# Two fillings of the score banks per pass in place of three, with the orders of all engines written anew

## The chip, the cores and the metric

The kernel runs on one core of one Trainium2 chip. The time is the device time of one execution in microseconds. The core has five engines that work side by side and meet at semaphores: TensorE (PE, with PEld for its weight loads), VectorE (DVE), ScalarE (ACT), GpSimd (POOL) and SyncE (SP), which here only issues DMAs.

## The reference

The input is 32 sequences of 256 tokens with 128 features. Each token goes through a feed-forward block, an attention block and the same feed-forward block again; the layer norms have no weights except inside the attention block.

```python
x = x + 0.5 * ffn(layernorm(x))          # ffn: silu(gate) * up, then down; 384 hidden
x = x + block(layernorm(x))              # below
x = x + 0.5 * ffn(layernorm(x))

def block(x):
    h = layernorm(x) * norm1_w + norm1_b
    q, k, v = h @ wq.T, h @ wk.T, h @ wv.T           # 16 heads of 8, rotary on q and k
    s = q @ k.T / sqrt(8) + mask                      # 0 <= t - s < 125, else -inf
    x = x + (softmax(s) @ v) @ wo.T * ls1
    h2 = layernorm(x) * norm2_w + norm2_b
    return x + (gelu(h2 @ w1.T + b1) @ w2.T + b2) * ls2
```

## The kernel before

**Pairs.** Two sequences (512 tokens) make a pair; there are 16 pairs. A pair's work is cut into named steps: `stat`, `rs`, `lnx`, `lnT`, `lnh`, `lo` (a layer norm with its transpose, and the split of its result into two parts), `gate`, `up`, `tanh`, `sg`, `mul`, `down`, `res` (a feed-forward block), `qk`, `rot`, `add`, `blkq`, `blkk`, `v`, `vx`, `vdma` (queries, keys and values), `max`, `mx`, `nm`, `nmT`, `nmx` (the row maxima), `main`, `exp`, `pv`, `norm`, `wo`, `u2` (softmax and output), `w1`, `gelu`, `w2`, `x2` (the inner feed-forward), `load`, `store`.

**Orders.** Five tables, `PE_ORDER` to `SP_ORDER`, hold for each engine the list of steps of one round with a lag: in round `k` the engine does the step for pair `k - lag`. `walk` runs the list for every round, so an engine's instructions stand strictly in that order, and an engine waits at a step whose input is late even if the next step is ready. An engine's round is not tied to another engine's; semaphores alone join them.

**The SP queue.** `SP_ORDER` has three steps: `vdma` issues 16 small DMAs that place the values of a pair as blocks (`vblk`), `load` fetches `x_in`, `store` writes a result. Each waits, in the queue, for its semaphore: `load` of pair `i` for `res` of `ffn1` of pair `i - 2` (it frees the buffer, L281), `vdma` for `vx` of its pair, `store` for `res` of `ffn2` of its pair (L298). With the lags before, a round of SP is: `vdma` of pair `k - 3`, `load` of pair `k`, `store` of pair `k - 4`.

**PSUM.** Four banks, `bx` (X), hold scores; one, `bo` (O), the softmax sums; three, `D0` to `D2`, everything else, by the table `BANK`. A step on PE waits until the step that used its bank last has been read out (`bank_free`).

**Scores.** Each sequence is scored twice: the pass `max` gives row maxima, the pass `main` the exponentials. Both work over eight blocks of 32 tokens with a band of at most 156 columns. The blocks of a pass don't fit into the four banks of X at once (512 columns each, one bank for each of four groups of heads). So `MAX_UNITS` and `MAIN_UNITS` cut the eight blocks into units, and one unit is one filling: PE writes the mask (L531, L554) and adds the products (L536, L559, L564); then DVE reduces the whole filling (`mx`, L707) or ACT takes its exponential (`exp`, L440); then X is free for the next. Before, each pass has three units, so a pair fills X twelve times.

Of the kernel before, what the change touches and what calls it, by code (L numbers as in the profile page):

```python
# [34 lines left out]
MAX_UNITS = ((0, 1, 2), (3, 4, 5), (6, 7))  # L35
MAX_FROM = (0, 0, 0, 0, 4, 36, 68, 100)
MAX_WIDE = (96, 96, 96, 156, 156, 156, 156, 156)
MAIN_UNITS = ((0, 1, 2), (3, 4), (5, 6, 7))
MAIN_WIDE = tuple(min(BAND, T - BLK * b) for b in range(NB))
MAX_AT = tuple(sum(MAX_WIDE[:b]) for b in range(NB))  # L40
# [5 lines left out]
    (1, "qk", 1), (2, "main", 0, 1), (1, "qk", 2), (2, "nmT", 1), (0, "lnT", "ffn1"), (2, "main", 0, 2), (1, "qk", 3),  # L46
    (2, "main", 1, 0), (2, "pv", 0), (0, "gate", "ffn1", 0), (3, "lnT", "ffn2"), (2, "main", 1, 1), (0, "up", "ffn1", 0),
    (0, "gate", "ffn1", 1), (2, "main", 1, 2), (3, "gate", "ffn2", 0), (0, "gate", "ffn1", 2), (1, "max", 0, 0),
    (2, "pv", 1), (0, "up", "ffn1", 1), (3, "gate", "ffn2", 1), (3, "up", "ffn2", 0), (1, "max", 0, 1), (1, "v"),
    (0, "up", "ffn1", 2), (2, "wo"), (1, "max", 0, 2), (3, "gate", "ffn2", 2), (0, "down", "ffn1"), (3, "up", "ffn2", 1),  # L50
# [67 lines left out]
def build(nc, a):  # L118
    with ExitStack() as ctx:
# [658 lines left out]
```

## Time and profile before

| | |
|---|---|
| median of three runs | 960.46 us (952.69 to 960.6) |
| profiled execution, its own time | 959.92 us |
| its span, first to last instruction | 958.1 us |
| busy share PE, PEld, DVE, ACT, POOL | 87%, 71%, 63%, 47%, 44% |
| granted TensorE clock, mean | 0.934 |
| median time from issue to landing: `x_in`, `vblk`, `out_y` | 3.0, 1.8, 2.3 us |

The granted clock is the share of 2.4 GHz that TensorE was given; it has two levels, 1.00 (2.4 GHz) and 0.50 (1.2 GHz), and a stretch's mean lies between them. Busy time of PE counts pipelined matmuls whole, so a busy PE isn't a PE at its peak. Stretches below are cut at the start of L597 (`w2`), which PE does once in each of its rounds.

### The profile page before, as it was taken

The page shows a single profiled execution, that of the slowest core. Times are in us where ns is not written, and L with a number is a line of the kernel's source. Part 1 is how long each engine was busy: PE and PEld are TensorE (multiplying, and loading weights), DVE is VectorE, ACT ScalarE, POOL GpSimd, SP SyncE. Part 2 cuts the span into 40 slices and gives each one's busy share as a digit, 9 for nine tenths or more (in the row PEclk, how much of TensorE's full clock was granted, in tenths as well). Part 3 has the DMA queues.
Part 4 walks back from the last instruction along what each step waited for, and adds up shares of the span by engine and source line. Part 5 has one row for each costly group of instructions (what it writes and reads, how often), then busy time and mean ns, then how long its engine had stood idle before and what let it go on. Part 6 is the DMA issues. An engine that isn't in the chain of part 4 may idle for free.

```text
span 958.1 us, 30660 instructions
## 1 busy us (share of the span) xinstructions
PE 832.7 (87%) x12992; PEld 676.0 (71%) x12992; DVE 606.8 (63%) x1265; ACT 447.0 (47%) x720; POOL 423.9 (44%) x746
## 2 busy tenths in 40 slices
PE   2478899898998989899898989989898899998874
PEld 2356678686786868678686868768687777776753
DVE  5384758575674857567485755848575685957232
ACT  2215273636455363645536364453636447363431
POOL 5334463525454352546435254553526455362311
PEclk9788999999997999999798998999899999999887
DMA  3000100101000010100001010000101000000000
GB/s 132 11 17 9 24 2 2 35 3 35 3 20 17 2 35 2 35 3 21 16 2 35 3 35 3 19 19 2 34 2 35 3 18 8 16 11 18 9 12 11
DMA packets 55623, 17.20 MB, mean 18 GB/s; under 512 B 37696, under 2 KB 54848, under 8 KB 55488
## 3 DMA queue, kind: packets, MB, share of 16 engines
q1 hardware_dynamic: 55488, 15.25, 6.6%
q8 instruction: 104, 1.70, 0.7%
q14 instruction: 31, 0.25, 0.1%
HBM read 6.84 MB, written 4.19 MB: 12 GB/s over the span
## 4 chain that ended last, share of the span: by engine, by line
PE 60%; POOL 11%; issue 10%; DVE 7%; SPq 6%; ACT 4%; DMA 2%; POOLq 0%; ACTq 0%; DVEq 0%
PE bo L576 9%; PE D L506 9%; PE D L456 8%; PE D L458 6%; PE D L457 5%; SPq L295 5%; PE bx L564 5%; PE bx L536 5%; PE D L492 3%; DVE nm L707 3%; POOL u L356 3%; PE D L586 2%; PE bx L531 2%; PE bx L554 2%; PE D L521 2%
## 5 line engine op out<-in xcount | busy, mean ns | idle before, releaser
L707 DVE TENSOR_REDUCE nm<-bx 128x12 f32<-128x1152 f32 (+2 forms) x96 | 157.5, 1640 | 30.8 <-PE bx L536 30.5
L440 ACT ACTIVATE pT<-bx 128x1872 f32<-128x1872 f32 (+2 forms) x96 | 117.5, 1224 | 61.0 <-PE bx L564 60.7
L423 ACT ACTIVATE th<-D 128x512 f32<-128x512 f32 x96 | 54.5, 598 | 177.2 <-PE D L458 176.4
L321 POOL TENSOR_TENSOR minus_mean_gelu<-mv_gelu,minus_one 128x4 f32<-128x4 f32 x16 | 3.2, 201 | 228.1 <-DVE mv_gelu L645 228.1
L576 PE MATMUL bo<-pT,vblk 128*32 128x156 f32 (+4 forms) x2048 | 100.7, 275 | 0.0
L712 DVE RECIPROCAL rden<-bo 128x256 f32<-128x256 f32 x32 | 56.3, 1758 | 67.1 <-PE bo L576 67.1
L576 PE MATMUL bo<-pT,fconst 128*32 128x156 f32 (+4 forms) x2048 | 94.4, 268 | 0.0
L506 PE MATMUL D<-wdown,act 128*128 128x128 f32 x768 | 91.8, 276 | 1.9 <-DVE act L661 1.9
L506 PEld LDWEIGHTS D<-wdown,act 128*128 128x128 f32 x768 | 89.8, 193 | 4.1 <-DVE act L661 2.9
L564 PE MATMUL bx<-qT,kblk 32*128 32x156 f32 (+4 forms) x2048 | 92.6, 313 | 0.0
L536 PE MATMUL bx<-kT,qblk 32*128 32x156 f32 (+1 forms) x2048 | 79.9, 283 | 0.0
L564 PEld LDWEIGHTS bx<-qT,kblk 32*128 32x128 f32 x2048 | 79.5, 211 | 0.0
L661 DVE TENSOR_TENSOR act<-th,D 128x512 f32<-128x512 f32 x96 | 64.5, 684 | 20.6 <-PE D L458 20.0
L686 DVE TENSOR_TENSOR rot<-D,fconst 128x512 f32<-128x512 f32 x64 | 42.7, 681 | 53.7 <-PE D L458 53.7
L456 PE MATMUL D<-hT_attn,wqk 128*128 128x512 f32 x64 | 34.7, 542 | 47.2 <-DVE x L681 40.7
L637 DVE BATCH_NORM_STATS2 stats_ffn<-x_in 128x6 f32<-128x128 f32 x64 | 13.9, 280 | 95.9 <-DMA x_in<-in_x 95.9
L536 PEld LDWEIGHTS bx<-kT,qblk 32*128 32x128 f32 x2048 | 74.0, 187 | 0.0
L492 PE MATMUL D<-ident,xn 128*128 128x128 f32 x256 | 48.1, 319 | 29.8 <-ACT xn L396 29.6
L654 DVE SCALAR_TENSOR_TENSOR th<-th,D 128x512 f32<-128x512 f32 x96 | 61.5, 677 | 16.5 <-ACT th L423 16.3
L576 PEld LDWEIGHTS bo<-pT,vblk 128*32 128x32 f32 x2048 | 66.8, 138 | 6.6 <-issue 4.0
L346 POOL TENSOR_TENSOR hT_back<-full_back,hT_back 128x512 fp32r<-128x512 f32 x32 | 40.9, 1278 | 65.4 <-ACT hT_back L415 54.4
L364 POOL TENSOR_TENSOR qT<-rot 128x512 f32<-128x512 f32 x16 | 20.4, 1276 | 104.0 <-DVE rot L686 104.0
(131 smaller groups left out, 1921.1 us busy)
## 6 DMA issues: line engine op xcount, KB each, us to landing
x_in<-in_x SPq DMA_DIRECT2D x16, 256.0 KB, 3.0
vblk<-vn SPq DMA_DIRECT2D x256, 16.0 KB, 1.8
out_y<-x SPq DMA_DIRECT2D x16, 256.0 KB, 2.3
bconst<-in_bconst SPq DMA_DIRECT2D x1, 575.0 KB, 4.6
w<-in_w SPq DMA_DIRECT2D x2, 256.0 KB, 5.8
wqkv<-in_wqkv SPq DMA_DIRECT2D x1, 320.0 KB, 3.5
fconst<-in_fconst SPq DMA_DIRECT2D x1, 276.0 KB, 4.1
gate_i<-in_w_gate SPq DMA_DIRECT2D x1, 192.0 KB, 2.5
```

The costliest lines, as they stand in the source:

```text
L440: sc.activation(pT[w][:, :, at:at + wide], bxv[:, :, 0:wide], ACT.Exp, scale=HD ** -0.5).then_inc(exp_done.sem, 1)
L456: pe.matmul(to, still[0], moving[0], start=True, stop=False)
L458: return pe.matmul(to, still[0], moving[1], start=False, stop=True)
L492: mm = pe.transpose(to[:, t * P:(t + 1) * P], xn[SIDE[w]][:, t], ident[:])
L506: mm = pe.matmul(to[:, t * D:(t + 1) * D], act[SIDE[w]][:, n, t * P:(t + 1) * P], wdown[:, n], start=(n == 0), stop=(n == CH - 1))
L536: mm = pe.matmul(bxv[:, g, to:to + MAX_WIDE[b]], qblk[w][rows_of(g), b].rearrange("p j t -> p (j t)"), kT[par][rows_of(g), first:first + M ...
L564: mm = pe.matmul(bxv[:, g, to:to + n], kblk[w][rows_of(g), b].rearrange("p j t -> p (j t)"), qT[par][rows_of(g), w * T + b * BLK:w * T + b ...
L576: mm = pe.matmul(bo[rows_of(g), half * T + b * BLK:half * T + b * BLK + n], still, pT[w][:, g, at:at + n], start=(b == 0 and half == 0), s ...
L654: ve.scalar_tensor_tensor(t, t, 1.0, bd[BANK["gate", w, c]][:], ALU.add, ALU.mult).then_inc(sg_done[w].sem, 1)
L661: ve.tensor_tensor(act[SIDE[w]][:, c], th[SIDE[w]][:, (CH * par + c) % 2], bd[BANK["up", w, c]][:], ALU.mult)\
L707: ve.tensor_reduce(nm[w][:, blocks[0]:blocks[-1] + 1].rearrange("p b g -> p g b"), bxv[:, :, 0:wide].rearrange("p g (b c) -> p g b c", b=l ...
L712: ve.reciprocal(rden[:], bo[:, T:2 * T]).then_inc(rden_done.sem, 1)
```

## The change

The units become two for each pass: blocks 0 to 4 and 5 to 7 for the maxima, 0 to 2 and 3 to 7 for the exponentials. So that five blocks fit into 512 columns, the bands of the first blocks in the `max` pass are cut to 64, 64, 96 and 128 columns (`MAX_WIDE`): 976 columns in place of 1068 for each sequence and group of heads. One reduce needs blocks of one width, so `MAX_RUNS` splits the first filling's reduce into four. The five orders and the bank table are written anew. The lags of `vdma` and `store` go from 3 and 4 to 4 and 6. POOL gets a wait for the `rs` of the pair before, which its own queue has behind it.

```diff
-MAX_UNITS = ((0, 1, 2), (3, 4, 5), (6, 7))
+MAX_UNITS = ((0, 1, 2, 3, 4), (5, 6, 7))
+MAX_RUNS = (((0, 1), (2,), (3,), (4,)), ((5, 6, 7),))
-MAX_WIDE = (96, 96, 96, 156, 156, 156, 156, 156)
-MAIN_UNITS = ((0, 1, 2), (3, 4), (5, 6, 7))
+MAX_WIDE = (64, 64, 96, 128, 156, 156, 156, 156)
+MAIN_UNITS = ((0, 1, 2), (3, 4, 5, 6, 7))
...
 VE_ORDER = (
...
+    (5, "res", "ffn2"), (3, "mx", 1, 1), (3, "blkk", 1), (0, "stat", "ffn1"), (2, "rot", 0), (4, "x2"), (2, "rot", 1),
...
 SP_ORDER = (
-    (3, "vdma"), (0, "load"), (4, "store"),
+    (4, "vdma"), (0, "load"), (6, "store"),
 )
...
                     pool.wait_ge(xn_done[w].sem, xn_done[w].of(i - 2))
+                    pool.wait_ge(rs.sem, rs.of(i - 1))
...
-                    wide = sum(MAX_WIDE[b] for b in blocks)
-                    ve.tensor_reduce(nm[w][:, blocks[0]:blocks[-1] + 1].rearrange("p b g -> p g b"),
-                                     bxv[:, :, 0:wide].rearrange("p g (b c) -> p g b c", b=len(blocks)), AX.X, ALU.max)\
-                        .then_inc(mx_done.sem, 1)
+                    for run in MAX_RUNS[c]:
+                        at, wide = MAX_AT[run[0]] - MAX_AT[blocks[0]], MAX_WIDE[run[0]]
+                        ins = ve.tensor_reduce(nm[w][:, run[0]:run[-1] + 1].rearrange("p b g -> p g b"),
+                                               bxv[:, :, at:at + wide * len(run)].rearrange("p g (b c) -> p g b c", c=wide),
+                                               AX.X, ALU.max)
+                    ins.then_inc(mx_done.sem, 1)
```

Everywhere else counts of three fillings become counts of two (`3 * w + c` to `2 * w + c`).

**The SP queue.** These are its DMAs from the last of the weights on, before.

```order
L286 DMA w<-in_w 128x512 x2
L283 DMA x_in<-in_x 128x4x128 x2
L295 DMA vblk<-vn 32x4x32 x16
L283 DMA x_in<-in_x 128x4x128
L295 DMA vblk<-vn 32x4x32 x16
L283 DMA x_in<-in_x 128x4x128
L300 DMA out_y<-x 128x4x128
```

And these now.

```order
L284 DMA w<-in_w 128x512 x2
L281 DMA x_in<-in_x 128x4x128 x3
L293 DMA vblk<-vn 32x4x32 x16
L281 DMA x_in<-in_x 128x4x128
L293 DMA vblk<-vn 32x4x32 x16
L281 DMA x_in<-in_x 128x4x128
L293 DMA vblk<-vn 32x4x32 x16
L281 DMA x_in<-in_x 128x4x128
L298 DMA out_y<-x 128x4x128
```

Counting the load of pair 0 ahead of the weights, the first store stood behind the load of pair 4 and now stands behind that of pair 6, so a store is two rounds older when it comes up; a pair's `vblk` moved back by one load.

**VectorE around the statistics of `x_in`.** One stretch of a round before, from `res` of `ffn2` (L671), which releases the store, to `x2` (L681).

```order
L671 TENSOR_TENSOR x<-x,D 128x512
L707 TENSOR_REDUCE nm<-bx 128x4x3
L698 TENSOR_SCALAR kblk<-kT,fconst 128x8x32 x4
L707 TENSOR_REDUCE nm<-bx 128x4x2
L698 TENSOR_SCALAR kblk<-kT,fconst 128x8x32 x4
L637 BN_STATS stats_ffn<-x_in 128x6 x4
L645 BN_AGGR mv_ffn<-stats_ffn 128x2 x4
L681 TENSOR_TENSOR x<-x1b,D 128x512
```

The same stretch now, from the first filling's reduces of the second sequence on.

```order
L707 TENSOR_REDUCE nm<-bx 128x4x2
L707 TENSOR_REDUCE nm<-bx 128x4 x3
L697 TENSOR_SCALAR kblk<-kT,fconst 128x8x32 x4
L670 TENSOR_TENSOR x<-x,D 128x512
L707 TENSOR_REDUCE nm<-bx 128x4x3
L697 TENSOR_SCALAR kblk<-kT,fconst 128x8x32 x4
L636 BN_STATS stats_ffn<-x_in 128x6 x4
L644 BN_AGGR mv_ffn<-stats_ffn 128x2 x4
L685 TENSOR_TENSOR rot<-D,fconst 128x512
L680 TENSOR_TENSOR x<-x1b,D 128x512
```

The statistics still follow close on `res` of `ffn2`. `res` of `ffn1` (L667), which releases the load, stands ahead of everything shown here, in the same round of this list.

**ScalarE around the gelu.** Before, from the gelu layer norm (`lnh`, L418) on; L432 is `nmx`, L396 the attention's `lnx`.

```order
L418 ACTIVATE full_back<-D,cols 128x512
L418 ACTIVATE hT_back<-D,cols 128x512
L445 ACT_TABLE_LOAD
L445 ACTIVATE act<-D,cols 128x512 x2
L432 ACTIVATE nmT<-D 128x256
L396 ACTIVATE xn<-x,shift_attn,lnr 128x128 x4
L445 ACTIVATE act<-D,cols 128x512 x2
```

And now.

```order
L431 ACTIVATE nmT<-D 128x256
L417 ACTIVATE full_back<-D,cols 128x512
L417 ACTIVATE hT_back<-D,cols 128x512
L395 ACTIVATE xn<-x,shift_attn,lnr 128x128 x4
L444 ACT_TABLE_LOAD
L444 ACTIVATE act<-D,cols 128x512 x4
```

The attention's `lnx` moved ahead of all four gelus, and `nmx` ahead of `lnh`.

## Rows read from the trace of the kernel before

**Rows 1.** First line of the page.

```profile
span 958.1 us, 30660 instructions
```

**Rows 2.** Busy time by stretch, cut at each `w2`; share of clock after PEclk.

```profile
0.00:123.60 123.60, 77.97 (x1055) 60.45 (x1056) 72.89 (x162) 38.25 (x66) 50.94 (x95) 0.88 0.13 38
123.60:173.90 50.30, 48.64 (x815) 40.09 (x813) 37.09 (x77) 27.59 (x45) 26.20 (x47) 1.00 0.04 10
173.90:229.50 55.60, 50.34 (x814) 41.22 (x813) 37.15 (x78) 27.77 (x45) 26.02 (x47) 0.97 0.07 16
...
677.20:734.30 57.10, 53.07 (x815) 43.07 (x813) 37.16 (x78) 27.88 (x45) 26.07 (x47) 0.91 0.07 15
734.30:789.90 55.60, 50.27 (x813) 41.11 (x813) 37.39 (x78) 27.77 (x45) 26.00 (x47) 0.97 0.07 17
789.90:840.30 50.40, 48.86 (x815) 40.25 (x813) 36.55 (x70) 27.72 (x45) 24.50 (x43) 1.00 0.06 12
840.30:885.90 45.60, 41.15 (x763) 33.45 (x762) 31.13 (x55) 22.61 (x32) 19.16 (x31) 1.00 0.07 14
885.90:929.50 43.60, 35.50 (x546) 28.34 (x543) 12.97 (x30) 20.28 (x28) 13.81 (x22) 0.84 0.05 11
```

**Rows 3.** Waits of the whole run: us in total, times, longest.

```profile
DVE stats_ffn L637 <- DMA x_in<-in_x: 95.9, 13, 8.6
PE D L456 <- DVE x L681: 40.7, 11, 4.0
```

**Rows 4.** Timeline of the SP queue, 500 to 520 us: start, duration, what.

```profile
502.10 0.39 SPq L300 DMA_DIRECT2D out_y<-x  x1
502.58 10.70 SPq L295 DMA_DIRECT2D vblk<-vn  x16
513.40 0.52 SPq L283 DMA_DIRECT2D x_in<-in_x  x1
```

**Rows 5.** Timeline of DVE in the same stretch; idle before, releaser in brackets.

```profile
501.38 0.69 DVE L671 TENSOR_TENSOR x<-x,D 128x512 f32<-128x512 f32 x1 [0.26 <-PE D L506]
...
516.49 0.87 DVE L637 BATCH_NORM_STATS2 stats_ffn<-x_in 128x6 f32<-128x128 f32 x4 [7.85 <-DMA x_in<-in_x]
```

**Rows 6.** Busy time of the stretch behind one such wait of PE.

```profile
461.00:471.24 10.24, 9.43 (x114) 6.93 (x118) 5.58 (x17) 4.30 (x9) 8.05 (x14) 0.50 0.01 3
```

**Rows 7.** Timeline of PE within 789.9 to 840.3 us.

```profile
805.39 0.47 PE L456 MATMUL D<-hT_ffn,wgate 128*128 128x512 f32 x1 [0.96 <-POOL hT_ffn L346]
...
811.73 0.30 PE L531 MATMUL bx<-bconst 32*128 32x288 bf16 x4
811.87 0.81 PE L536 MATMUL bx<-kT,qblk 32*128 32x96 f32 x24
...
818.34 0.38 PE L531 MATMUL bx<-bconst 32*128 32x468 bf16 x4
818.54 0.96 PE L536 MATMUL bx<-kT,qblk 32*128 32x156 f32 x24
...
835.88 0.31 PE L531 MATMUL bx<-bconst 32*128 32x312 bf16 x4 [0.35 <-DVE nm L707]
```

**Rows 8.** Timeline of DVE in the same stretch: two reduces.

```profile
812.82 1.36 DVE L707 TENSOR_REDUCE nm<-bx 128x12 f32<-128x1152 f32 x1 [1.28 <-PE bx L536]
...
819.59 2.11 DVE L707 TENSOR_REDUCE nm<-bx 128x12 f32<-128x1872 f32 x1
```

**Rows 9.** Timeline of POOL: first and last of the nine instructions of `rs` for the attention.

```profile
501.54 0.20 POOL L321 TENSOR_TENSOR minus_mean_attn<-mv_attn,minus_one 128x4 f32<-128x4 f32 x1
...
505.56 0.20 POOL L343 TENSOR_TENSOR shift_attn<-minus_mean_attn,lnr 128x4 f32<-128x4 f32 x1
```

**Rows 10.** Timeline of ACT around the gelu, 789.9 to 840.3 us.

```profile
834.61 1.28 ACT L445 ACT_TABLE_LOAD   x1 [3.19 <-PE D L458]
...
837.33 1.64 ACT L396 ACTIVATE xn<-x,shift_attn,lnr 128x128 f32<-128x128 f32 x4
```

**Rows 11.** Wait of PE for X, 0 to 123.6 us: us in total, times, longest.

```profile
PE bx L531 <- DVE nm L707: 4.3, 4, 1.9
```

More of the change, by code:

```diff
@@ L45 @@
 PE_ORDER = (
[L46 to L50, printed above, removed]
@@ L51 @@
-    (3, "up", "ffn2", 2), (1, "max", 1, 0), (2, "lnT", "gelu"), (3, "down", "ffn2"), (1, "max", 1, 1), (2, "w1", 0),
-    (1, "nmT", 0), (2, "w1", 1), (1, "max", 1, 2), (2, "w1", 2), (2, "w1", 3), (1, "main", 0, 0), (0, "lnT", "attn"),
-    (2, "w2"), (0, "qk", 0),
[7 rows of a table added]
 )
 VE_ORDER = (
[3 rows of a table removed]
-    (3, "blkk", 0), (3, "mx", 1, 2), (3, "blkk", 1), (0, "stat", "ffn1"), (4, "x2"), (2, "rot", 0), (2, "rot", 1),
+    (5, "res", "ffn2"), (3, "mx", 1, 1), (3, "blkk", 1), (0, "stat", "ffn1"), (2, "rot", 0), (4, "x2"), (2, "rot", 1),
@@ L60 @@
     (4, "stat", "ffn2"), (2, "rot", 2), (2, "rot", 3), (2, "blkq", 0), (3, "norm", 0), (1, "sg", "ffn1", 0),
-    (1, "mul", "ffn1", 0), (2, "blkq", 1), (2, "mx", 0, 0), (1, "sg", "ffn1", 1), (1, "sg", "ffn1", 2),
-    (4, "sg", "ffn2", 0),
[4 rows of a table added]
 )
 SC_ORDER = (
-    (3, "lnx", "gelu"), (3, "lnh", "gelu"), (3, "gelu", 0), (3, "gelu", 1), (2, "nmx", 0), (1, "lnx", "attn"),
-    (3, "gelu", 2), (3, "gelu", 3), (1, "lnh", "attn"), (2, "exp", 0, 0), (0, "lnx", "ffn1"), (2, "exp", 0, 1),
-    (2, "nmx", 1), (2, "exp", 0, 2), (3, "lnx", "ffn2"), (0, "lnh", "ffn1"), (2, "exp", 1, 0), (0, "tanh", "ffn1", 0),
@@ L68 @@
-    (3, "lnh", "ffn2"), (2, "exp", 1, 1), (2, "exp", 1, 2), (3, "tanh", "ffn2", 0), (0, "tanh", "ffn1", 1),
-    (0, "tanh", "ffn1", 2), (3, "tanh", "ffn2", 1), (1, "vx"), (3, "tanh", "ffn2", 2),
+    (0, "lnx", "ffn1"), (2, "exp", 0, 1), (0, "lnh", "ffn1"), (2, "exp", 1, 0), (0, "tanh", "ffn1", 0),
+    (0, "tanh", "ffn1", 1), (2, "exp", 1, 1), (3, "lnx", "ffn2"), (0, "tanh", "ffn1", 2), (3, "lnh", "ffn2"), (1, "vx"),
+    (3, "tanh", "ffn2", 0), (3, "tanh", "ffn2", 1), (3, "tanh", "ffn2", 2), (2, "lnx", "gelu"), (1, "nmx", 0),
@@ L70 @@
+    (2, "lnh", "gelu"), (0, "lnx", "attn"), (2, "gelu", 0), (2, "gelu", 1), (2, "gelu", 2), (2, "gelu", 3),
+    (0, "lnh", "attn"), (1, "exp", 0, 0), (1, "nmx", 1),
 )
 POOL_ORDER = (
-    (2, "nm", 0), (0, "rs", "ffn1"), (3, "lo", "gelu"), (1, "rs", "attn"), (2, "nm", 1), (3, "ux"), (1, "lo", "attn"),
-    (1, "add", 0), (3, "rs", "ffn2"), (2, "uu"), (0, "lo", "ffn1"), (3, "lo", "ffn2"), (1, "add", 1), (2, "rs", "gelu"),
+    (3, "uu"), (0, "rs", "ffn1"), (4, "lo", "ffn2"), (2, "nm", 0), (3, "rs", "gelu"), (1, "rs", "attn"), (3, "lo", "gelu"),
@@ L74 @@
+    (3, "ux"), (2, "nm", 1), (1, "lo", "attn"), (1, "add", 0), (0, "lo", "ffn1"), (1, "add", 1), (3, "rs", "ffn2"),
 )
 SP_ORDER = (
-    (3, "vdma"), (0, "load"), (4, "store"),
+    (4, "vdma"), (0, "load"), (6, "store"),
 )
 BANK = {
[9 rows of a table removed]
[8 rows of a table added]
 }
@@ L239, in build @@
         vblk_done = count("vblk_done", 16 * 16)
-        max_full = count("max_full", 6)
-        mx_done = count("mx_done", 6)
+        max_full = count("max_full", 4)
+        mx_done = count("mx_done", 4)
         nm_done = count("nm_done", 2 * 5)
@@ L244, in build @@
         nmt_done = count("nmt_done", 2)
-        main_full = count("main_full", 6)
-        exp_done = count("exp_done", 6)
+        main_full = count("main_full", 4)
+        exp_done = count("exp_done", 4)
         pv_done = count("pv_done", 2)
@@ L366, in part @@
                     n = 5 * w
-                    pool.wait_ge(mx_done.sem, mx_done.of(i, 3 * w + 3))
+                    pool.wait_ge(mx_done.sem, mx_done.of(i, 2 * w + 2))
                     pool.wait_ge(nmt_full.sem, nmt_full.of(i - 1, w + 1))
@@ L429, in part @@
                 elif name == "nmx":
-                    sc.wait_ge(main_full.sem, main_full.of(i - 1, 3 * w + 3))
+                    sc.wait_ge(main_full.sem, main_full.of(i - 1, 2 * w + 2))
                     sc.wait_ge(nmt_full.sem, nmt_full.of(i, w + 1))
@@ L438, in part @@
                     sc.wait_ge(pv_done.sem, pv_done.of(i - 1, w + 1))
-                    sc.wait_ge(main_full.sem, main_full.of(i, 3 * w + c + 1))
+                    sc.wait_ge(main_full.sem, main_full.of(i, 2 * w + c + 1))
                     sc.activation(pT[w][:, :, at:at + wide], bxv[:, :, 0:wide], ACT.Exp, scale=HD ** -0.5).then_inc(exp_done.sem, 1)
@@ L466, in _ @@
                 "v": lambda i: (vn_done.sem, vn_done.of(i)),
-                "max": lambda i, s, n: (mx_done.sem, mx_done.of(i, 3 * s + n + 1)),
+                "max": lambda i, s, n: (mx_done.sem, mx_done.of(i, 2 * s + n + 1)),
                 "nmT": lambda i, s: (nmt_done.sem, nmt_done.of(i, s + 1)),
-                "main": lambda i, s, n: (exp_done.sem, exp_done.of(i, 3 * s + n + 1)),
+                "main": lambda i, s, n: (exp_done.sem, exp_done.of(i, 2 * s + n + 1)),
                 "pv": lambda i, s: (ot_done.sem, ot_done.of(i, s + 1)),
@@ L569, in part @@
                     pe.wait_ge(vblk_done.sem, vblk_done.of(i))
-                    pe.wait_ge(exp_done.sem, exp_done.of(i, 3 * w + 3))
+                    pe.wait_ge(exp_done.sem, exp_done.of(i, 2 * w + 2))
                     for b in range(NB):
@@ L691, in part @@
                     if name == "blkq":
-                        ve.wait_ge(max_full.sem, max_full.of(i - 1, 3 * w + 3))
+                        ve.wait_ge(max_full.sem, max_full.of(i - 1, 2 * w + 2))
                         ve.wait_ge(r_done.sem, r_done.of(i, 1))
                     else:
-                        ve.wait_ge(main_full.sem, main_full.of(i - 1, 3 * w + 3))
+                        ve.wait_ge(main_full.sem, main_full.of(i - 1, 2 * w + 2))
                         ve.wait_ge(r_done.sem, r_done.of(i, 2))
@@ L704, in part @@
                         ve.wait_ge(nm_done.sem, nm_done.of(i - 1, 5 * w + 1))
-                    ve.wait_ge(max_full.sem, max_full.of(i, 3 * w + c + 1))
-                    wide = sum(MAX_WIDE[b] for b in blocks)
-                    ve.tensor_reduce(nm[w][:, blocks[0]:blocks[-1] + 1].rearrange("p b g -> p g b"),
-                                     bxv[:, :, 0:wide].rearrange("p g (b c) -> p g b c", b=len(blocks)), AX.X, ALU.max)\
-                        .then_inc(mx_done.sem, 1)
+                    ve.wait_ge(max_full.sem, max_full.of(i, 2 * w + c + 1))
+                    for run in MAX_RUNS[c]:
[4 more added lines that the diff above has]
+                    ins.then_inc(mx_done.sem, 1)
                 elif name == "norm":
```

31 rows, old and new, of tables (BANK, PE_ORDER, VE_ORDER) are left out of this document.

## The prediction, made before the changed kernel was run

> **What bounds the kernel now.** I read the page first. Its busy shares name PE as the fullest engine but not what holds the other eighth of the span of 958.1 us [rows 1]. So I cut the span at every `w2` of PE and let the view by stretches show each round [rows 2]. The reader is to see three kinds. Eleven rounds, from 173.9 to 789.9 us, take 616.0 us together, 56.0 each, at a clock of 0.91 to 0.97. Two rounds, the one before them and the one after, take 50.3 and 50.4 us at a clock of 1.00, and PE runs as many matmuls in them (815, 814, 815). The rest is a head of 123.6 us, two draining rounds of 45.6 and 43.6, and a tail of 28.6. So the full work of a round fits into 50.35 us, and eleven rounds lose 5.7 us each to something that the other two lack.
>
> The list of waits names it [rows 3]. DVE waited 95.9 us for the load of `x_in`, some 8 us a time, and PE waited 40.7 us, eleven times, for the `x2` that stands next on DVE. The SP queue and DVE, read side by side, show the ring [rows 4, 5]. `res` of `ffn2` ends at 502.07; only then may the store go (502.10); behind it in the same queue stand the sixteen block transfers, 10.70 us of issuing; behind those the load, issued at 513.40 and landed at 516.49. DVE has little in between and sits idle for 7.85 us. Then come the statistics, `x2`, and PE. The round waits on a queue's order, for data that are needed a whole round later.
>
> The wait costs twice. In the last row on this, 10.24 us directly behind such a wait of PE ran at a clock of 0.50, that is at 1.2 GHz [rows 6]: half of that, 5.1 us, is lost. Rounds at a mean clock of 0.97 lose less, 0.03 of 55.6 or 1.7 us [rows 2].
>
> **The change part by part.**
>
> *The SP queue.* The store now belongs to a pair two rounds older, whose `res` ended over a round ago, so the store doesn't wait and nothing queues behind it. The load waits for `res` of `ffn1`, which stands in DVE's list ahead of five reduces, eight `kblk` products and more before the statistics want the data. It needs 3.1 us from issue to landing [rows 4, 5]. The two longest things in between, the reduces of a first filling and of a second (2.5 and 2.1 us, worked out below), cover that alone. The sixteen transfers come after the load of the round before and a store, and their lag grew by a round, so they are issued (10.70 us) while nothing waits for the load. Who waits for them is `pv`. From `down` of `ffn1` to `pv` stand 25 of PE's 41 steps of a round, by their number an estimate of 30 us; `res`, load, store, transfers and landing need about 0.7 + 0.5 + 0.4 + 10.7 + 1.8 = 14.1 (the last from the page's table of landings). `x2` also waits for a store, issued right behind the load; it lands with it, under the same cover. So the wait of 8 us goes, PE's wait on `x2` goes, and with them the half clock. Price: eleven rounds fall to the undisturbed 50.35, 616.0 - 553.9 = 62.1 us.
>
> *The clock.* In the undisturbed rounds PE waited up to 0.96 us at a time and handed X over twelve times, and the clock stayed at 1.00 [rows 2, 7]. So I take 1.00 for the new rounds and lose nothing there. The Trainium skill (TensorE: Matmul & The Clock Gate, section "A second HAM failure mode: psum-queue depth-cycling") speaks against that: a PE that cycles through PSUM banks and idles briefly between groups can swing between the two clocks. By the row a round stands at 48.5 us, as summed below; by the rule alone it would be 53.6, one half-clock stretch more, as in the second rival. The trace so far sides with the row: twelve handovers a round did not do it.
>
> *Two fillings for three.* PE: a maxima pass had mask steps of 0.14 (811.73 to 811.87), 0.20 (818.34 to 818.54) and one of the smaller kind, 0.48 in all; it will have two of the larger kind, about 0.42: 0.12 for two sequences [rows 7]. The number of products stays at 32 a pass; their columns go from 1068 to 976. Twelve products (24 records) of 96 columns take 0.81, of 156 columns 0.96: 0.15 for 180 columns, so 92 columns are 0.08, or 0.15 for two sequences. The exponentials keep their columns. Four changes from one kind of work to another fall away; no row prices one. Bounds: 0 and 0.2 each (the whole mask step of a filling). I take the middle, 0.1, rounded up for the four mask issues of `main`, 0.5 in all.
>
> DVE: two reduces give 0.75 us for 720 more elements and 0.16 fixed [rows 8]. The first filling now has 2032 elements in four reduces: 2.12 + 4 x 0.16 = 2.8, some 0.3 less where they overlap, so 2.5; the second takes 2.11. Together that is no more than the three reduces before, and DVE is busy for 37 of a round's 50 us [rows 2]: cost nothing, covered by DVE's own idle time. If that cover went, it would be 0.1 us a round. ACT: two fixed parts fewer per sequence; ACT is busy for 28 us a round: nothing.
>
> *The new order.* It removes PE's waits of the undisturbed round (0.96 for `hT_ffn`, 0.35 for the reduce of the unit that no longer exists, 1.31 in all) [rows 7], since ACT no longer does the `lnx` of `ffn2` ahead of the `lnh` of `ffn1` that PE waited for, and X has fewer handovers. It adds one: the fourth `w1` wants the bank of the first, which a gelu must read after a table load of 1.28 us [rows 10], while PE has two other `w1` to do. Bounds 0 and 1.3; I take 0.2, near the lower end, for the order before has the same load at this place, and the two waits above are PE's only ones in that round. Where waits of this size remain that no row shows, the end of the range has them.
>
> *POOL's added wait* is for its own earlier work in the same queue: nothing.
>
> Sum for one round: 50.35 - 1.31 - 0.12 - 0.15 - 0.5 + 0.2 = 48.5 us. Ends: 47.6 (no gelu wait, the larger price of a change, 0.3 of small stretches gone as well) and 50.1 (only the masks and columns gained). Thirteen rounds: 716.7 to 630.5, so 86.2 us less. Head: PE waits there 4.3 us for reduces that release X [rows 11]; with two handovers for three I take all of it, 4.3, ends 0 and 10 (its clock is 0.88, so some half clock may go too). The two draining rounds do without one block each and get 1.5 each, 3.0, ends 0 and 6. Tail: 0. Span 958.1 - 93.5 = 864.6; the profiled execution was 1.8 above its span (959.92), and 0.5 below the median of the runs. **Forecast: 866 us.**
>
> **The rivals.**
>
> *New waits of the old size.* The order was made from durations; what it doesn't know (engines that slow each other) turns into waits of one to three us in total. For: banks D0 to D2 are handed over without slack at the gelu. Against: PE waited 1.31 us in a round of the old order. A round of 50.4 to 52 gives 13 x 51.2 = 665.6, that is 51.1 less than now, and with head and drain about 902.
>
> *The clock falls once in every round.* One wait of over three us would do it, as `x2` shows now, or many short stops: 48.5 + 5.1 = 53.6, thirteen rounds 696.8, 20 us less, about 933 with head and drain. For: eleven rounds have such a stretch now. Against: the two rounds at 1.00. The many short stops are what the Trainium skill (TensorE: Matmul & The Clock Gate, the section named above) describes.
>
> *The ring is not opened.* Some wait holds SP before the load as now, say `vdma` for a late `vx`, and a round stays near 55.6: about 951 to 959, no change. Against: `vx` of that pair is a round older than before.
>
> *Slower.* ACT's `lnx` of the attention (1.64 us) moved ahead of the gelus, into ACT's wait of 3.19 us for PE, and leaves 1.55 [rows 10]. It needs POOL's nine instructions of `rs`, 4.2 us, which start after DVE's statistics and behind POOL's other work [rows 9]. If `rs` comes later than 1.55 us, every gelu does, then the banks of `w1`, and PE stands. From about 4.6 us late PE stands for 3 us and the half clock follows: 48.5 + 3 + 5.1 = 56.6, more than the 55.1 of the mean of the thirteen; at 58 a round the kernel takes about 990. For: the chain is the tightest in the new order. Against: POOL is busy for 26 us of a round [rows 2].
>
> **How the numbers follow.** Chances: forecast 0.73, waits of the old size 0.12, clock 0.07, ring not opened 0.05, slower 0.03. The time is the forecast's. Its own ends are 13 x 47.6 with the larger gains of head and drain, 846, and 13 x 50.1 with none, 894. The range is 843 to 902: it holds nearly all of the first case and reaches to the middle of the second, and leaves about a fifth out. Runs of this kernel lie within about 1% (952.69 to 960.6), so a change under 1% can't be told from none. Faster by over 1% are the first three cases, 0.92; within 1% is the fourth, 0.05; slower the last, 0.03.
>
> **What would show it.** Right: DVE's wait for `x_in` under 1 us a round; a load on SP well ahead of its statistics; PE's wait on `x2` gone; a clock of 1.00 in every full round; rounds of 48 to 49 us between two `w2`. Wrong: rounds of 48.5 that still hold half-clock stretches; a new releaser at the head of PE's waits (a gelu, or POOL's `rs` behind it); `vblk` as a releaser of `pv`. The gain of the fillings alone should be small, 1 us a round; if the refills turn out to carry more than the queue, my split is wrong even if the sum holds.

## The result, and the profile after

The changed kernel takes 871.33 us (median of four runs, 868.68 to 874.15) against 957.61 us (952.69 to 960.6) for the kernel before: a ratio of 0.9104, 95% interval 0.9049 to 0.9159. The forecast was 866. The profiled execution took 874.15 us, its span is 872.4.

The first line of its page answers to [rows 1].

```profile
span 872.4 us, 30085 instructions
```

The view by stretches, cut at each `w2` (now L596), answers to [rows 2]: length, then busy time of PE, PEld, DVE, ACT and POOL, then the granted clock.

```profile
0.00:121.10 121.10, 77.95 (x1030) 63.42 (x1030) 74.65 (x175) 39.10 (x66) 52.68 (x96) 0.86 0.14 38
121.10:169.90 48.80, 47.73 (x800) 40.20 (x796) 37.43 (x78) 27.66 (x44) 25.86 (x46) 1.00 0.06 13
169.90:218.70 48.80, 47.72 (x801) 40.23 (x797) 37.95 (x83) 27.73 (x44) 25.96 (x47) 1.00 0.08 19
...
608.70:657.40 48.70, 47.63 (x800) 40.18 (x796) 37.95 (x83) 27.62 (x44) 25.97 (x47) 1.00 0.10 24
706.20:754.90 48.70, 47.63 (x800) 40.19 (x796) 36.70 (x74) 27.61 (x44) 24.25 (x42) 1.00 0.06 13
754.90:800.90 46.00, 41.91 (x750) 34.22 (x746) 31.38 (x59) 21.00 (x29) 19.46 (x32) 0.96 0.07 14
800.90:842.30 41.40, 32.44 (x539) 27.26 (x535) 12.76 (x29) 19.75 (x26) 12.26 (x20) 0.92 0.03 8
842.30:872.40 30.10, 16.56 (x78) 14.03 (x78) 6.66 (x16) 4.52 (x9) 2.89 (x5) 0.77 0.03 10
```

The two kinds of round are gone. All thirteen full rounds, 121.1 to 754.9 us, take 633.8 us together, 48.75 each, at full clock. Before they took 716.7.

The list of waits answers to [rows 3]: us in total, times, longest.

```profile
ACT L444 <- PE D L457: 32.3, 16, 3.5
...
PE D L455 <- DVE x L670: 7.7, 14, 0.7
...
PE D L505 <- DVE act L660: 7.5, 16, 1.6
...
DVE stats_ffn L636 <- DMA x_in<-in_x: 5.6, 2, 4.1
```

DVE's wait for the load fell from 95.9 us in thirteen waits to 5.6 in two. PE's wait on `x2` is not in the list any more. In its place stands a small one, on `res` of `ffn2` (L670).

The SP queue of one round answers to [rows 4].

```profile
642.02 0.37 SPq L281 DMA_DIRECT2D x_in<-in_x  x1
642.49 0.45 SPq L298 DMA_DIRECT2D out_y<-x  x1
643.03 11.23 SPq L293 DMA_DIRECT2D vblk<-vn  x16
```

And VectorE in that round, from `res` of `ffn1` on, answers to [rows 5] and [rows 8].

```profile
641.30 0.69 DVE L667 TENSOR_TENSOR x<-x_in,D 128x512 f32<-128x512 f32 x1 [0.48 <-PE D L505]
...
647.49 2.46 DVE L707 TENSOR_REDUCE nm<-bx 128x8 f32<-128x512 f32 x4
649.87 2.66 DVE L697 TENSOR_SCALAR kblk<-kT,fconst 128x256 f32<-128x256 f32 x4
652.45 0.67 DVE L670 TENSOR_TENSOR x<-x,D 128x512 f32<-128x512 f32 x1
653.05 2.10 DVE L707 TENSOR_REDUCE nm<-bx 128x12 f32<-128x1872 f32 x1
...
656.63 0.86 DVE L636 BATCH_NORM_STATS2 stats_ffn<-x_in 128x6 f32<-128x128 f32 x4
```

`res` of `ffn1` ends at 641.99 and the load is issued at 642.02; the statistics start 14.6 us later, without a wait. The store is issued right behind the load, for an old result. The sixteen transfers follow when nobody waits for the load.

TensorE in that round answers to [rows 7]: both fillings of sequence 1's maxima, and its longest wait.

```profile
644.34 0.39 PE L530 MATMUL bx<-bconst 32*128 32x508 bf16 x4
644.56 1.33 PE L535 MATMUL bx<-kT,qblk 32*128 32x64 f32 x40
...
647.72 2.92 PE L505 MATMUL D<-wdown,act 128*128 128x128 f32 x24 [0.31 <-DVE act L660]
650.57 0.38 PE L530 MATMUL bx<-bconst 32*128 32x468 bf16 x4
650.78 0.96 PE L535 MATMUL bx<-kT,qblk 32*128 32x156 f32 x24
...
652.24 0.40 PE L457 MATMUL D<-hT_back,w 128*128 128x512 f32 x1
653.18 0.50 PE L455 MATMUL D<-hT_back,w 128*128 128x512 f32 x1 [0.54 <-DVE x L670]
```

The second `w1` (653.18) wants a bank that `res` of `ffn2` reads, and that step stands behind the `kblk` of 2.66 us on DVE.

### The profile page after: what moved, and what is told of

Read it like the earlier page. It is cut to its first block and busy times, and to the rows that moved or that the text cites. A ratio compares the mean times of both kernels' runs of the same rounds, so it can differ in the third digit from the quotient of the medians.

```text
span 872.4 us, 30085 instructions
## 1 busy us (share of the span) xinstructions
PE 788.6 (90%) x12736; PEld 661.8 (76%) x12736; DVE 616.0 (71%) x1329; ACT 444.2 (51%) x688; POOL 422.8 (48%) x746
## 5 line engine op out<-in xcount | busy, mean ns | idle before, releaser
L707 DVE TENSOR_REDUCE nm<-bx 128x8 f32<-128x512 f32 (+4 forms) x160 | 146.0, 962 | 6.1 <-PE bx L535 6.1
L439 ACT ACTIVATE pT<-bx 128x1872 f32<-128x1872 f32 x64 | 111.8, 1747 | 62.1 <-PE bx L563 61.9
L422 ACT ACTIVATE th<-D 128x512 f32<-128x512 f32 x96 | 57.1, 595 | 128.4 <-PE D L457 123.5
L563 PE MATMUL bx<-qT,kblk 32*128 32x156 f32 (+4 forms) x2048 | 77.5, 290 | 0.0
L535 PE MATMUL bx<-kT,qblk 32*128 32x156 f32 (+3 forms) x2048 | 74.9, 285 | 0.0
L491 PE MATMUL D<-ident,xn 128*128 128x128 f32 x256 | 41.7, 288 | 32.7 <-ACT xn L395 32.7
L563 PEld LDWEIGHTS bx<-qT,kblk 32*128 32x128 f32 x2048 | 69.2, 192 | 0.0
L697 DVE TENSOR_SCALAR kblk<-kT,fconst 128x256 f32<-128x256 f32 x128 | 66.8, 581 | 0.0
L596 PE MATMUL D<-w,act 128*128 128x128 f32 x512 | 63.0, 283 | 0.9 <-ACT act L444 0.9
L596 PEld LDWEIGHTS D<-w,act 128*128 128x128 f32 x512 | 60.0, 196 | 3.7 <-issue 2.5
```

Of the source, the lines that this page charges most:

```text
L422: sc.activation(th[SIDE[w]][:, (CH * par + c) % 2], bd[BANK["gate", w, c]][:], ACT.Tanh, scale=0.5)\
L439: sc.activation(pT[w][:, :, at:at + wide], bxv[:, :, 0:wide], ACT.Exp, scale=HD ** -0.5).then_inc(exp_done.sem, 1)
L535: mm = pe.matmul(bxv[:, g, to:to + MAX_WIDE[b]], qblk[w][rows_of(g), b].rearrange("p j t -> p (j t)"), kT[par][rows_of(g), first:first + M ...
L563: mm = pe.matmul(bxv[:, g, to:to + n], kblk[w][rows_of(g), b].rearrange("p j t -> p (j t)"), qT[par][rows_of(g), w * T + b * BLK:w * T + b ...
L596: mm = pe.matmul(to[:, t * D:(t + 1) * D], act[BACK][:, n, t * P:(t + 1) * P], w2[:, n], start=(n == 0), stop=(n == CF - 1))
L697: ins = ve.tensor_scalar(to[w][:, :, j], src[par][:, w * T:(w + 1) * T].rearrange("p (b t) -> p b t", b=NB), head_rows[:, j:j + 1], None, ...
```

## The experiments

Two theories stood against each other after the result. By the first, the SP queue carried the gain, some 62 of 83 us in the full rounds, and fillings and orders the rest. By the second, the fillings carried it: each one saved takes a hand-over of X off TensorE.

**The new queue alone**, in the kernel before:

```diff
-    (3, "vdma"), (0, "load"), (4, "store"),
+    (4, "vdma"), (0, "load"), (6, "store"),
```

> The kernel before, with the lags of the SP queue alone changed (transfers 3 to 4, store 4 to 6); twelve fillings, old orders. If the store's place in the queue is what cost the eleven rounds, each falls from 56.0 to the undisturbed 50.35: 62 us less, about 896 us, with DVE's wait for x_in under 1 us a round and a clock of 1.00 in the full rounds. If the two fillings and the new orders of PE, DVE and ACT carry the gain, this stays within 10 us of before, 948 or more.

Measured: 896.82 us (895.27 to 898.08), ratio 0.937, 0.9345 to 0.9394. One of its full rounds in the view by stretches:

```profile
630.30:680.60 50.30, 48.78 (x814) 40.18 (x813) 37.68 (x79) 27.69 (x45) 26.00 (x47) 1.00 0.08 18
```

Its thirteen rounds take 654.9 us (between the `w2` at 126.4 and 781.3), 61.8 less than before, at full clock. That was forecast as 62.1. Put in first, the queue is worth 61.8 of the 82.9 us that the full rounds gained, and the rest of the change 21.1.

**One lag alone.** Of the two lags in that line, the store's is enough by itself, and one round of it:

```diff
-    (3, "vdma"), (0, "load"), (4, "store"),
+    (3, "vdma"), (0, "load"), (5, "store"),
```

> The kernel before, with the lag of the store alone going from 4 to 5; the transfers keep theirs. If it is the store's wait for a fresh result that holds transfers and load behind it, one round is enough: the same 896 us as with both lags changed. If the transfers' own lag matters (10.7 us of issuing ahead of each load), it stays above 930 us.

Measured: 895.93 us (894.52 to 898.9), ratio 0.9365, 0.9337 to 0.9393; its thirteen rounds take 654.8 us, as with both lags (654.9). So the cause is a store that waits at the head of a queue, for a `res` that just ends; how old it is beyond that, and the place of `vblk` besides, add nothing. The lag of `vdma` was not changed by itself.

**The old queue in the changed kernel.**

```diff
-    (4, "vdma"), (0, "load"), (6, "store"),
+    (3, "vdma"), (0, "load"), (4, "store"),
```

> The changed kernel with the old lags of the SP queue (transfers 3, store 4); two fillings and all other orders as changed. Queue theory: the store again waits for res of ffn2, which ends at 653.1 us in the changed kernel's round; 0.4 of store, 11.2 of transfers and 3.1 of load later the statistics start at 668 in place of 656.6. DVE stands for 11 us, PE for about 5 (the next rot frees the bank of lnT), and the half clock costs 1.7 to 5.1 more: rounds of 56 to 59 us in place of 48.75, 950 to 988 us. If the fillings and orders carry the gain, it stays under 890 us.

Measured: 950.03 us (948.84 to 953.29), ratio 0.9926, 0.9904 to 0.9949. Its waits show the ring again.

```profile
DVE stats_ffn L636 <- DMA x_in<-in_x: 129.2, 14, 12.0
...
PE D L491 <- DVE rot L685: 55.0, 11, 5.8
```

Eleven rounds take 55.9 us each (168.7 to 783.7), as long as the 56.0 before. With this queue the orders and the fillings save next to nothing in these rounds: the round lasts as long as the ring, and what PE saves it spends in a longer wait, now at another place. Put in last, on top of orders and fillings, the queue is therefore worth more than 61.8: all thirteen rounds take 712.5 us here and 633.8 in the changed kernel, 78.7 less.

**Filling PE's wait.** The prediction said that the wait costs twice, since the clock is halved behind it. Here, in the kernel before, PE does fourteen products ahead of the one that waits for `x2`; their results are never read.

```diff
+                if name == "qk" and w == 2 and 3 <= i <= 13:
+                    pe.wait_ge(ot_done.sem, ot_done.of(i - 2, 2))
+                    for n in range(14):
+                        pe.matmul(bo[:], wqk2[0][:, 0:P], hT["attn"][0][:], start=True, stop=True, skip_group_check=True)
                 pe.wait_ge(*bank_free
```

> The kernel before, with 14 matmuls of 512 columns (0.23 us each, 3.2 us, their result is never read) put ahead of the step of PE that waits for x2, in the eleven rounds with that wait, so that PE is busy where it stood. The ring of store, transfers, load, statistics and x2 is untouched. If the half clock behind the wait lies on the ring, the round loses it: the half-clock stretches of the eleven rounds add up to 68 us, half of that, 34 us, is lost time, so 924 to 935 us at a clock of 1.00. If the slower PE work lies beside other waits of the ring, the time stays within 5 us of before, or grows by what the added matmuls overrun.

Measured: 956.84 us (954.05 to 964.91, ten runs), ratio 1.001, 0.9986 to 1.0033: no change. The eleven stalled rounds as one stretch, first in the kernel before:

```profile
173.90:789.90 616.00, 565.20 (x8934) 461.31 (x8933) 409.54 (x858) 306.06 (x495) 286.38 (x507) 0.94 0.07 16
```

and with PE's wait filled:

```profile
176.60:792.10 615.50, 584.08 (x9087) 476.88 (x9087) 409.37 (x858) 307.44 (x495) 287.13 (x507) 0.99 0.07 16
```

The mean clock rose from 0.94 to 0.99 (the granted clock was 0.50 for 68 us of these rounds before, and for 17 us here), and the rounds gained 0.5 us. The trace shows where it went. In the kernel before, in a round with the shorter half-clock stretch, the products behind the wait run slowly (0.63 for one of 0.40), and then PE waits once more. First the step on DVE that PE waits for:

```profile
238.66 0.66 DVE L681 TENSOR_TENSOR x<-x1b,D 128x512 f32<-128x512 f32 x1
```

and PE behind it:

```profile
239.37 0.79 PE L456 MATMUL D<-hT_attn,wqk 128*128 128x512 f32 x1 [3.74 <-DVE x L681]
239.97 0.63 PE L457 MATMUL D<-hT_attn,wqk 128*128 128x512 f32 x1
...
249.97 0.47 PE L456 MATMUL D<-hT_ffn,wgate 128*128 128x512 f32 x1 [0.77 <-POOL hT_ffn L346]
```

From `x2` to the first `gate` it is 11.31 us. What that `gate` waits for is the end of a chain on GpSimd, which starts behind a `rot` of DVE and runs without a gap; its first and last instruction:

```profile
240.60 1.27 POOL L364 TENSOR_TENSOR qT<-rot 128x512 f32<-128x512 f32 x1 [8.04 <-DVE rot L686]
...
248.56 1.27 POOL L346 TENSOR_TENSOR hT_ffn<-full_ffn,hT_ffn 128x512 fp32r<-128x512 f32 x1
```

In the experiment PE ran at full speed there; the first row is `x2` on DVE:

```profile
522.37 0.66 DVE L685 TENSOR_TENSOR x<-x1b,D 128x512 f32<-128x512 f32 x1
...
519.44 3.53 PE L490 MATMUL bo<-hT_attn,wqk 128*128 128x512 f32 x14
523.08 0.50 PE L456 MATMUL D<-hT_attn,wqk 128*128 128x512 f32 x1
...
533.75 0.47 PE L456 MATMUL D<-hT_ffn,wgate 128*128 128x512 f32 x1 [1.89 <-POOL hT_ffn L346]
...
537.24 0.63 PE L457 MATMUL D<-hT_ffn,wup 128*128 128x512 f32 x1
```

From `x2` to `gate` it is now 11.38 us, and the wait for POOL grew from 0.77 to 1.89. POOL's chain sets that stretch, not TensorE. Only in the kernel before's four or five rounds with a half-clock stretch of 7 to 10 us ([rows 6] is one of those) did the `gate` come later than in its others, by up to 1.9 us, 7.7 us in all.

The experiment won these back and lost them elsewhere: in five of its eleven rounds a half-clock stretch came later, behind `pv`, as the last row shows (0.63 again), where nothing covers it. These five rounds take 57.0 us on average. The other six have no half clock at all and still take 55.1, 4.75 more than an undisturbed round: that is the ring alone. The half clock costs up to 1.9 us a round where it is not covered, and next to nothing where POOL covers it.

The Trainium skill (TensorE: Matmul & The Clock Gate, section "HAM oscillation — how this bites in real kernels") counts the wall time lost as half of the time at the low clock. An estimate by that rule, half of the 51 us by which that time fell, is a gain of 26 us in this experiment; the measurement decides, and it is 0.5 in these rounds.

**Two fillings back to three, for the exponentials**, in the changed kernel:

```diff
-MAIN_UNITS = ((0, 1, 2), (3, 4, 5, 6, 7))
+MAIN_UNITS = ((0, 1, 2), (3, 4), (5, 6, 7))
...
-    (2, "main", 0, 1), (1, "qk", 1), (0, "lnT", "ffn1"), (1, "qk", 2),
+    (2, "main", 0, 1), (1, "qk", 1), (0, "lnT", "ffn1"), (2, "main", 0, 2), (1, "qk", 2),
...
-    (0, "up", "ffn1", 0), (0, "gate", "ffn1", 2),
+    (0, "up", "ffn1", 0), (0, "gate", "ffn1", 2), (2, "main", 1, 2),
```

> The changed kernel with one of its two passes cut back: the exponentials' scores are filled three times a sequence again (blocks 0-2, 3-4, 5-7), the maxima's stay at two; the queue order and all else stay. A refill's price in the changed kernel is read from its trace: 3.04 us for two fillings of this pass against 3.20 us for three before, so 0.16 us a sequence, 0.3 us a round. Theory (the queue carries the gain, a filling saved is worth its own overhead): rounds of 49.0 to 49.4 us, +4 to +8 us in all, 875 to 880 us, the clock stays 1.00 in the full rounds. Rival (the fillings carry the gain: each saved one takes a whole hand-over of the bank between two engines off TensorE, 1 us or more): two more a round cost 2 us or more, so 897 us or more.

Measured: 883.45 us (881.65 to 883.65), ratio 0.9227, 0.9199 to 0.9255. A round:

```profile
617.10:666.70 49.60, 48.49 (x809) 40.45 (x805) 37.99 (x83) 27.91 (x46) 26.01 (x46) 1.00 0.10 23
```

It is 0.85 us longer, and PE's busy time grew by 0.86 (48.49 for 47.63): no new wait in the list, and 0.43 us a filling, where the first theory's range ended at about 0.3 and the rival's began at 1. Both missed, the first by far less. Counted from the start of one step to the start of the next, the filling that was cut in two takes 0.89 and 0.96 us in place of 1.69, so 0.16 of the 0.43 are its own. The rest lies on the steps beside it: a `gate` and an `up` that took 0.70 each take 0.79 and 0.80 with a filling between them, and the transposes of `lnT` 0.64 in place of 0.35, a short wait for X among them. (ACT's `exp` steps are split to match; the maxima stay as they are. Other places for these fillings were not tried.)

**Three fillings for the maxima**, with the new, narrower bands:

```diff
-MAX_UNITS = ((0, 1, 2, 3, 4), (5, 6, 7))
+MAX_UNITS = ((0, 1, 2), (3, 4), (5, 6, 7))
...
-    (2, "pv", 1), (3, "lnT", "ffn2"), (1, "max", 0, 1), (1, "v"), (2, "wo"),
+    (2, "pv", 1), (1, "max", 0, 1), (3, "lnT", "ffn2"), (1, "v"), (1, "max", 0, 2), (2, "wo"),
...
-    (2, "lnT", "gelu"), (1, "nmT", 0), (3, "down", "ffn2"), (1, "max", 1, 1),
+    (2, "lnT", "gelu"), (1, "max", 1, 1), (1, "nmT", 0), (3, "down", "ffn2"), (1, "max", 1, 2),
```

> The changed kernel with the other pass cut back: the maxima's scores are filled three times a sequence (blocks 0-2, 3-4, 5-7) with the changed kernel's narrow mask widths, the exponentials' stay at two. By the traces two fillings of this pass take 2.58 us of TensorE against 2.88 us for three before. Theory (a filling saved is worth its overhead): 0.3 us a sequence, 0.6 us a round, +5 to +10 us with a short wait for the third reduce, 876 to 882 us, clock 1.00 in the full rounds. Rival (a saved filling takes a whole hand-over off TensorE): 2 us a round or more, 897 us or more.

Measured: 915.99 us (909.51 to 917.29), ratio 0.9558, 0.9514 to 0.9601, which is the rival's number. A round by stretches:

```profile
636.60:688.10 51.50, 48.00 (x809) 40.20 (x805) 36.53 (x82) 27.76 (x44) 26.06 (x46) 1.00 0.10 22
```

And PE's waits in that round: us, times, longest.

```profile
PE bx L530 <- DVE nm L707: 1.4, 1, 1.4
PE D L520 <- ACT hT_back L414: 1.2, 1, 1.2
PE D L455 <- ACT act L444: 0.7, 1, 0.7
PE D L455 <- DVE x L667: 0.2, 1, 0.2
```

PE is busy for only 0.37 us more than in the changed kernel, and idle for 3.5 instead of 1.07. Two of the waits are of the places that I had given the fillings: one was refilled while DVE still reduced it (1.4), and `v` (L520) had lost the filling that covered its wait for ACT (1.2).

**The same three fillings at other places.** That left open whether a third filling costs a hand-over wherever it stands.

```diff
-    (1, "v"), (1, "max", 0, 2), (2, "wo"),
+    (1, "max", 0, 2), (1, "v"), (2, "wo"),
...
-    (1, "max", 1, 1), (1, "nmT", 0), (3, "down", "ffn2"), (1, "max", 1, 2), (2, "w1", 0), (2, "w1", 1),
+    (1, "nmT", 0), (1, "max", 1, 1), (3, "down", "ffn2"), (2, "w1", 0), (1, "max", 1, 2), (2, "w1", 1),
...
-    (4, "mul", "ffn2", 2), (2, "mx", 1, 0), (2, "mx", 1, 1), (2, "blkk", 0),
+    (2, "mx", 1, 0), (4, "mul", "ffn2", 2), (2, "blkk", 0), (2, "mx", 1, 1),
```

> Again the changed kernel with the maxima's scores in three fillings, as in the run that took 916 us, but with other places for them: TensorE has the whole `down` or the transposes between two fillings, not a product of 0.2 to 0.9 us, and `w1` 0 stands ahead of the last one; VectorE takes the first reduce of sequence 1 one place earlier and the spread of k for sequence 0 between the first two. In the run before TensorE was idle 3.5 us a round against 1.07 in the changed kernel and busy 48.00 against 47.63. Theory (a third filling costs its own 0.2 us on TensorE, and the rest was the place): rounds of 48.8 to 49.4 us, 872 to 882 us. Rival (the hand-over of the one score bank costs TensorE over 1 us for each filling wherever it stands): rounds of 50.5 us or more, 895 us or more.

Measured: 880.56 us (879.77 to 881.79), ratio 0.918, 0.9145 to 0.9214.

```profile
616.60:665.50 48.90, 47.68 (x809) 40.17 (x805) 36.36 (x83) 27.98 (x44) 26.04 (x46) 1.00 0.10 24
```

The round is 48.92 us, 0.17 more than with two fillings; of the 9 us of the whole, about 6 came in the head, whose first `w2` starts at 127.2 instead of 121.1. The amount of work is the same as in the run before, and 2.5 us a round, 32 us in thirteen, were the place. As a number the rival falls. But 0.17 is not the price of two fillings, for it is a net of two things. In the first sequence the third filling does take a hand-over of X off TensorE, about as the rival says:

```profile
643.42 0.38 PE L532 MATMUL bx<-bconst 32*128 32x468 bf16 x4 [0.95 <-DVE nm L709]
```

By starts, the stretch from that sequence's first filling to `wo` is 1.15 us longer than in the changed kernel. In the second sequence the stretch from its first filling to the last `w1` is 0.95 us shorter: `w1` 0, which now stands ahead of the last filling, takes the wait for `res` of `ffn2` away, 0.8 us over the four `w1`. That gain has nothing to do with a third filling; the last run below has it with two. So "wherever it stands" is refuted by the second sequence alone.

**`res` of `ffn2` ahead of `kblk`**, in the changed kernel:

```diff
-    (5, "res", "ffn2"), (3, "mx", 1, 1), (3, "blkk", 1),
+    (3, "mx", 1, 1), (3, "blkk", 1),
...
-    (2, "mx", 1, 0), (2, "blkk", 0),
+    (2, "mx", 1, 0), (4, "res", "ffn2"), (2, "blkk", 0),
```

> The changed kernel with one step moved on VectorE: the last residual addition of the second feed-forward part (0.6 us) goes ahead of the spread of k for sequence 0 (2.66 us), behind which it stood. In the changed kernel's trace TensorE waits 0.54 us a round for that addition before the second product of the GELU part. Theory (the wait is on the path): rounds of 48.2 to 48.5 us, 3 to 7 us less, 864 to 868 us. Rival (the bank is free earlier, but TensorE then waits as long for the GELU of the step before or the spread of k comes too late): rounds of 48.7 to 48.8 us, 870 to 873 us.

Measured: 870.19 us (868.8 to 871.84), ratio 0.9093, 0.9059 to 0.9127; its rounds are 48.73 against 48.75. PE's waits of one round:

```profile
PE D L455 <- ACT act L444: 0.7, 1, 0.7
PE D L505 <- DVE act L660: 0.3, 1, 0.3
```

The wait on `res` is gone, and a slightly longer one on the gelu stands in its place: the very one that the prediction had priced, at the fourth `w1`. The rival holds. In the changed kernel this wait was covered by the other.

**Other banks.** The same move, and besides it fourteen of PE's steps in other banks and four of its steps moved by one or two places:

```diff
-    (3, "up", "ffn2", 1), (1, "max", 1, 0), (3, "up", "ffn2", 2), (2, "lnT", "gelu"), (1, "nmT", 0),
-    (3, "down", "ffn2"), (1, "max", 1, 1), (2, "w1", 0), (2, "w1", 1),
+    (1, "max", 1, 0), (3, "up", "ffn2", 2), (1, "nmT", 0), (2, "lnT", "gelu"),
+    (3, "down", "ffn2"), (2, "w1", 0), (1, "max", 1, 1), (2, "w1", 1),
...
-    ("w1", 3): "D0", ("lnT", "gelu"): "D2", ("down", "ffn2"): "D1", ("w1", 0): "D0", ("w1", 1): "D1",
+    ("w1", 3): "D1", ("lnT", "gelu"): "D0", ("down", "ffn2"): "D2", ("w1", 0): "D1", ("w1", 1): "D0",
...
```

(Of the banks five of the fourteen are shown, gathered from several lines. `up` of `ffn2` 1 now stands two steps earlier and `qk` 1 directly behind `qk` 0.)

> The changed kernel with the residual addition moved as in the run before it, and with other banks for fourteen of TensorE's products and four of its steps moved by one place, chosen so that a bank's reader is done before the bank's next writer comes. Two fillings, queue order and all amounts of work are the same. TensorE's waits for banks in a full round of the changed kernel add up to 0.85 us at two places; its instructions alone are busy for 47.7 of 48.75 us. Theory (what is left in a round is TensorE's own work and these waits): rounds of 47.7 to 48.2 us, 860 to 866 us in all. Rival (new hand-overs wait in their turn, as the changed kernel's did at another place than forecast): 48.5 us or more, 868 us or more.

Measured: 855.61 us (853.23 to 857.9), ratio 0.894, 0.8904 to 0.8976, faster than either kernel and below the range that I had given. A round:

```profile
596.10:643.30 47.20, 46.95 (x801) 40.09 (x797) 37.99 (x83) 28.11 (x44) 26.06 (x46) 1.00 0.10 24
```

It is 1.56 us shorter than the changed kernel's, though that one's two listed waits added up to 0.85, and the 0.31 of them at `down`, which waits there for its own input (`act`), are still 0.2 here. The rest was in its busy time, 47.63 against 46.95. By starts, 0.82 of the 1.56 lie at the four `w1`, 0.44 at `up` and `gate` of `ffn2`, and most of the rest between the first sequence's last maxima filling and `wo`; part of it are delays, part steps of one kind that now follow each other. A wait shows smaller in the idle column than it costs: between the last two rows on TensorE of the changed kernel above, 0.94 us pass from start to start (652.24 to 653.18), where an undelayed product follows after 0.23. So 0.71 are lost and 0.54 are shown as idle, because the first row's 0.40 counts as busy to its end. A delay under some 0.2 us shows as no idle time at all; whoever looks for such ones compares starts.

## Why the prediction held

**The ring** was right, in cause and size. The queue's new lags, alone in the kernel before, are worth 61.8 us in the full rounds (forecast 62.1), and the store's place alone does it. The load's cover was 14.6 us where 3.1 are needed. That `vblk` has time until `pv` held too: no wait of `pv` for it is in the trace.

**The clock** was right in the sum: all thirteen rounds ran at 1.00. The rule of the Trainium skill that I had weighed against it (TensorE: Matmul & The Clock Gate, section "A second HAM failure mode: psum-queue depth-cycling") did not come true here: X is filled eight times a round and the banks D0 to D2 thirty-one times, with waits of up to 0.7 us, and the clock is 1.00 for 634 us.

**"The wait costs twice" was wrong.** It stood ahead of the sum, which didn't need it, since I took the undisturbed rounds whole; but it would have priced two of the rivals too high. The experiment that filled PE's wait shows that the half clock lay beside POOL's chain: of the 62 us that eleven stalled rounds lost, it was 1.9 us at most in four or five rounds, so under 10, and the rest was the ring, which takes 55.1 us a round at full clock too.

**The fillings** were forecast at 0.77 us a round (masks 0.12, columns 0.15, change-overs 0.5). From start to start, the second sequence's maxima now take 1.48 and 1.10 us, 2.58 in all, where its three fillings in the undisturbed round took 0.87, 1.10 and 0.77, 2.74 in all; a sequence's exponentials take 3.04 for 3.20. That is 0.16 for each, so 0.32 a round for the maxima, near the 0.27 of masks and columns, and 0.32 for the exponentials, which I had left in the rounding of the change-overs: this term was mis-sized. A change-over has no clean price from these runs: the exponentials' third fillings cost 0.43 each, which is 0.27 above their own time and over my bound of 0.2, but a short wait is in it; the maxima's cost 0.17 or 2.67 a round by their place, and the 0.17 holds a gain that isn't theirs.

**The new order** was forecast at -1.31 + 0.2 = -1.11 us a round. The old waits went, as said. The new ones were of 0.85 us in place of 0.2, and not at the gelu but at the second `w1` and at `down`: I had looked for waits behind ACT and not behind DVE's long `kblk`. So the waits that the list shows gave 0.46 and not 1.11; this is the term of the sum that was furthest off. The gelu's wait existed, at 0.7, within my bounds of 0 to 1.3 but far from the 0.2 that I took; it hid behind the other one until that was moved away. The 21.1 us that the queue doesn't explain are 1.62 a round; less 0.64 for the fillings' own time and 0.46 for the listed waits, about 0.5 are left for change-overs and for delays too short to be listed, and no run here takes these apart.

**The sum.** A round came out at 48.75 (forecast 48.5), thirteen at -82.9 us (-86.2). The head gave 2.5 (4.3), the draining rounds 1.8 (3.0), and the tail took 1.5 (0); together -85.7 for -93.5. That the round is so near is partly luck: the exponentials' fillings gave more than forecast and the waits less. The head can't carry a reading: up to its first `w2` the run that filled PE's wait does what the kernel before does, and took 126.2 us for 123.6. Draining rounds and tail were not looked into. The last step of the recorded sum, 864.6 + 1.8 + 0.5, gives 866.9, where I wrote 866.

**The rivals.** The slower one, by way of ACT's `lnx` of the attention, was never near: in the row on waits, ACT stands 32.3 us in 16 waits ahead of the table load of the gelu, for PE, so about 2 us a round of slack were left behind `lnx`. "Waits of the old size" described the mechanism in small: 0.85 against the 1.31 before. The refills carried less than the queue: together with the new order they are the 21.1 of 82.9 us that the queue alone leaves.

## What to carry to other kernels

Look first at what stands behind a waiting instruction in an in-order DMA queue: here one store, issued one round too early for its data, cost 6% of the kernel, and one number in a table gave it back. Before a stall's half clock is added to its price, look whether the next thing behind it waits for another engine anyway; if so, only what is longer than that cover counts. When a buffer is to be refilled fewer times, the amount of work saved is small (0.16 us a sequence and pass here), and the places decide: with the same three fillings a round took 51.42 or 48.92 us, by where they and one product beside them stood.

## What was unexpected of the hardware

The low clock appeared and left time almost unchanged: a mean of 0.94 and one of 0.99 over eleven rounds gave 616.0 and 615.5 us, since most of it lay under another engine's work and the rest came back at a place without cover. And a stretch of half clock came where no wait of PE was as long as the 3.1 to 4.0 us that it had come with before: with that wait filled, five of eleven rounds had one behind `pv`, after a wait of 1.89 us for POOL that all eleven had. What decides in which rounds it comes was not settled.
